# Attention keys tiled at multiples of 128, with unnormalised probabilities and output rows scaled by reciprocal sums

## The edit

Queries stay tiled at 0, 37, 165, 293, 421; keys and values are now tiled at 0, 128, 256, 384, 512, the last key tile being 37 wide. The probabilities are transposed as ScalarE leaves them. The 37 queries at the start of each aligned block lie across two tiles, so what was one transpose of a block becomes a 128-column transpose and a product of 37 rows with columns of the identity (the edges). Per pair, transposes go in three groups (key tile 0; 1 and 3; 2 with the edges) through three PSUM banks, and all transposed probabilities have their own place instead of two alternating buffers. GpSimd widens the reciprocal sums to 64 columns per head, PE transposes them, ScalarE copies the result to the output's place, and VectorE multiplies the output by it. GpSimd takes over the upper part of the weight split, and the lower part overwrites the raw piece. The projection of K moves next to that of Q, and scores of query tile 1 span 166 columns instead of 256. The diff, cut to its core:

```diff
+KSTART = [128 * j for j in range(NT)]
+KSIZE = [min(128, T - 128 * j) for j in range(NT)]
+EDGE = T - KSTART[-1]
+KSPAN = T + EDGE
+KBACK = KSPAN - 128
+SHARE0 = 2 * 128 + NT * EDGE
+TGROUPS = [(0,), (1, 3), (2,)]
+
...
+        turn_banks = [turned[0], turned[1], y_first]
...
+            def probT(h, j, lo, hi):
+
+                at = KSPAN * j if h == 0 else T + KBACK * (NT - 1 - j)
+                return shared[0:KSIZE[j], at + lo:at + hi]
+
+            edges = [shared[:, 0:NT * KSPAN].rearrange("p (k n) -> p k n", k=NT)[:, :, 0:EDGE],
+                     shared[:, T:T + NT * KBACK].rearrange("p (k n) -> p k n", k=NT)[:, :, 0:EDGE]]
...
-                    def norm(b, p):
-
-                        for k, i in enumerate(DOWNWARD):
-
-                            pool.wait_ge(share_done, (b * NPAIR + p) * NT + k + 1)
-                            for h in [h for h in range(2) if (i, h) in BY_POOL]:
-                                rows = prob[0:SIZE[i], p % 2, h, P_AT[i]:P_AT[i] + SEEN[i]]
-                                nc.gpsimd.tensor_tensor(
-                                    rows, rows, share[0:SIZE[i], p % 2, i, h:h + 1].to_broadcast(
-                                        [SIZE[i], SEEN[i]]), ALU.mult).then_inc(norm_done, 1)
-
                     def split_lower(b, p):
                         if p == 0:
                             pool.wait_ge(zero_out, 32)
                         for k in range(2):
+                            pool.wait_ge(es_in[k], (b * NPAIR + p) * 16 + 16)
+                            pool.sem_inc(passed_pool, 1)
+                            nc.gpsimd.tensor_copy(es_hi[:, k, :], es_raw[:, k, :]).then_inc(es_hi_done, 1)
                             pool.wait_ge(es_hi_done, (b * NPAIR + p) * 2 + k + 1)
-                            nc.gpsimd.tensor_tensor(es_lo[:, k, :], es_raw[:, k, :], es_hi[:, k, :].bitcast(F32),
+                            nc.gpsimd.tensor_tensor(es_raw[:, k, :].bitcast(F32R), es_raw[:, k, :], es_hi[:, k, :].bitcast(F32),
                                                     ALU.subtract).then_inc(es_lo_done, 1)
+
+                    def widen(b, p):
+
+                        for k, i in enumerate(DOWNWARD):
+                            pool.wait_ge(share_done, (b * NPAIR + p) * NT + k + 1)
+                            pool.sem_inc(passed_pool, 1)
+                            nc.gpsimd.tensor_copy(wide[0:SIZE[i], i, :].rearrange("p (h n) -> p h n", h=2),
+                                                  share[0:SIZE[i], p % 2, i, :].unsqueeze(2).to_broadcast([SIZE[i], 2, 64])
+                                                  ).then_inc(wide_done, 1)
...
-                        parts = [(0, HT), (HT, TP)] if wide else [(0, max(n, 256) if i else n)]
+                        parts = [(0, HT), (HT, TP)] if wide else [(0, n)]
...
-                    def turn_p(b, p, j):
+                    def turn_p(b, p, group):
                         at_pair = b * NPAIR + p
                         for h in range(2):
-                            pe.wait_ge(turn_done[h], 1 + at_pair * NTURN + j)
-                            for i in reversed(range(max(j, 1), NT)):
-                                if j == 0 and i in (NT - 1, 1):
-
-                                    if (min(i, 2), h) == BY_DVE:
-                                        pe.wait_ge(norm_dve_done, at_pair + 1)
-                                    else:
-                                        pe.wait_ge(norm_done, at_pair * len(BY_POOL) + BY_POOL.index((min(i, 2), h)) + 1)
-                                    pe.sem_inc(passed_pe, 1)
-                                at = (i - max(j, 1)) * 128
-                                mm = nc.tensor.transpose(
-                                    turned[h][0:SIZE[j], at:at + 128],
-                                    prob[:, p % 2, h, P_AT[i] + START[j]:P_AT[i] + START[j] + SIZE[j]],
-                                    ident[:, :])
+                            item = 2 * group + h
+                            into = turn_banks[item % 3]
+                            if item == 0:
+                                pe.wait_ge(y_done, 1 + at_pair)
+                                pe.sem_inc(passed_pe, 1)
+                                pe.wait_ge(turn_done[0], 1 + at_pair * NTURN)
+                                pe.sem_inc(passed_pe, 1)
+                                pe.wait_ge(turn_done[1], 1 + at_pair * NTURN)
+                                pe.sem_inc(passed_pe, 1)
+                            elif item == 2:
+                                pe.wait_ge(y_done, 1 + at_pair)
+                            elif item >= 3:
+                                pe.wait_ge(turn_done[(item - 3) % 2], 1 + at_pair * NTURN + (item - 3) // 2 + 1)
+                            at = 0
+                            for j in TGROUPS[group]:
+                                for i in reversed(range(j + 1, NT)):
+                                    if j == 0 and i in (NT - 1, 1):
+
+                                        pe.wait_ge(exp_done, at_pair * NS + 2 * DOWNWARD.index(min(i, 2)) + 2)
+                                        pe.sem_inc(passed_pe, 1)
+                                    mm = nc.tensor.transpose(
+                                        into[:, at + (i - j - 1) * 128:at + (i - j) * 128],
+                                        prob[:, p % 2, h, P_AT[i] + KSTART[j]:P_AT[i] + KSTART[j] + 128],
+                                        ident[:, :])
+                                at += (NT - 1 - j) * 128
+                            if item == 4:
+                                pe.wait_ge(turn_done[1], 1 + at_pair * NTURN + 2)
+                                pe.sem_inc(passed_pe, 1)
+                                pe.wait_ge(wide_done, (at_pair + 1) * NT)
+                                pe.sem_inc(passed_pe, 1)
+                                for i in DOWNWARD:
+                                    shares = turned[0][:, START[i] - T0:START[i] - T0 + 128] if i else (
+                                        turned[1][:, SHARE0:SHARE0 + T0])
+                                    nc.tensor.transpose(shares, wide[0:SIZE[i], i, :], ident[0:SIZE[i], 0:SIZE[i]])
+                            if group == NTURN - 1:
+                                pe.wait_ge(exp_done, (at_pair + 1) * NS)
+                                pe.sem_inc(passed_pe, 1)
+                                for k in range(NT):
+                                    j = NT - 1 - k if h else k
+                                    rows = SIZE[j]
+                                    mm = nc.tensor.matmul(
+                                        into[0:EDGE, at + k * EDGE:at + (k + 1) * EDGE],
+                                        prob[0:rows, p % 2, h, P_AT[j] + KSTART[j]:P_AT[j] + KSTART[j] + EDGE],
+                                        ident[0:rows, rows - EDGE:rows], start=True, stop=True)
                             mm.then_inc(turn_ready[h], 1)
-
-                    def turn_first(b, p):
-
-
-                        pe.wait_ge(y_done, 1 + b * NPAIR + p)
-                        pe.wait_ge(norm_done, (b * NPAIR + p + 1) * len(BY_POOL))
-                        pe.sem_inc(passed_pe, 1)
-                        for h in range(2):
-                            mm = nc.tensor.transpose(y_first[0:T0, 128 + 64 * h:128 + 64 * h + T0],
-                                                     prob[0:T0, p % 2, h, 0:T0], ident[0:T0, 0:T0])
-                        mm.then_inc(first0_ready, 1)
                     def weigh(b, p, j):
                         at_pair = b * NPAIR + p
                         if j == 0:
                             pe.wait_ge(y_done, 1 + at_pair)
-                        at = START[max(j, 1)] - T0
                         for h in range(2):
-                            pe.wait_ge(turn_done[h], 1 + at_pair * NTURN + j + 1)
-                        if j == 0:
+                            pe.wait_ge(turn_done[h], 1 + at_pair * NTURN + (NTURN if j else 1))
+                        if j in (0, NT - 1):
                             pe.sem_inc(passed_pe, 1)
+                        lo = max(KSTART[j], T0)
                         for h in range(2):
                             cols = slice(p * 128 + 64 * h, p * 128 + 64 * h + 64)
-                            mm = nc.tensor.matmul(y_text[64 * h:64 * h + 64, at:512], v[0:SIZE[j], j, cols],
-                                                  probT[0:SIZE[j], j % 2, h, 0:512 - at],
+                            mm = nc.tensor.matmul(y_text[64 * h:64 * h + 64, lo - T0:512], v[0:KSIZE[j], j, cols],
+                                                  probT(h, j, lo - KSTART[j], T - KSTART[j]),
                                                   start=(j == 0), stop=(j == NT - 1))
                         mm.then_inc(pv_done, 1)
                     def weigh_first(b, p):
-                        pe.wait_ge(first0_done, b * NPAIR + p + 1)
```

(193 more changed lines are left out.)

16 lines of the change are left out of this document (4 added, 12 removed).

## The computation

```python
a = jnp.einsum('nhtd,nhsd->nhts', q, k) * scale
causal = jnp.arange(t)[:, None] < jnp.arange(t)[None, :]
a = jnp.where(causal[None, None, :, :], -jnp.inf, a)
a = jax.nn.softmax(a, axis=3)
y = jnp.einsum('nhts,nhsd->nthd', a, v).reshape(n, t, -1)
return y @ w_o
...
h = h + _L0_attn_ref(_layernorm(h, axis=-1), ...)
h = h + _L0_ffn_ref(_layernorm(h, axis=-1), ...)
```

## Baseline

| what | value |
|---|---|
| time, median of 3 runs | 947.58 us (946.05 to 950.75) |
| profiled execution, its own time | 950.31 us |
| its span | 948.6 us |
| PE busy | 854.0 us (90%) |
| PEld busy | 652.3 us (69%) |
| DVE busy | 540.0 us (57%) |
| ACT busy | 432.6 us (46%) |
| POOL busy | 384.0 us (40%) |
| mean granted clock of PE | 0.945 |
| PE busy from 100 to 260 us | 152.58 us |
| PE busy from 260 to 460 us | 191.31 us |
| PE busy from 460 to 660 us | 190.90 us |

### Profiler output for the unedited kernel

The page is one execution under the profiler, slowest core; times in us unless marked ns, Lnnn a source line. Parts: engine busy times, 40 slices in busy tenths (PEclk is TensorE's granted clock), DMA queues, the critical chain, the costliest instruction groups (busy, mean ns, idle before and its releaser), DMA issues. The chain is left out here.

```text
span 948.6 us, 19393 instructions
## 1 busy us (share of the span) xinstructions
PE 854.0 (90%) x5952; PEld 652.3 (69%) x5952; DVE 540.0 (57%) x1562; ACT 432.6 (46%) x1188; POOL 384.0 (40%) x460
## 2 busy tenths in 40 slices
PE   4999999989999998999999999998079998999992
PEld 3766666777666686666668767747078887888882
DVE  2776666745666664666767566645643443444441
ACT  2357767505767631777671466751003322223220
POOL 1045646303646420556550233421153444455541
PEclk9999999999999997999999999989558999999997
DMA  9503232311233311232421000001782666543334
GB/s 223 158 2 121 81 134 91 101 61 39 98 125 99 113 57 61 68 123 79 134 82 59 21 2 2 1 1 45 259 288 46 178 178 178 146 88 59 55 47 115
DMA packets 57346, 90.52 MB, mean 95 GB/s; under 512 B 5974, under 2 KB 27080, under 8 KB 57192
## 3 DMA queue, kind: packets, MB, share of 16 engines
q1 hardware_dynamic: 49176, 78.16, 25.1%
q0 software_dynamic: 8064, 11.02, 6.9%
HBM read 53.11 MB, written 37.68 MB: 96 GB/s over the span
## 5 line engine op out<-in xcount | busy, mean ns | idle before, releaser
L406 POOL TENSOR_TENSOR prob<-prob,share 128x549 f32<-128x549 f32 (+4 forms) x288 | 188.1, 676 | 296.2 <-DVE share L910 292.0
L716 ACT ACTIVATE prob<-prob,low 128x549 f32<-128x549 f32 (+4 forms) x320 | 169.2, 530 | 29.0 <-DVE low L904 26.2
L904 DVE CUSTOM_DVE_ANT_0 prob<-work,mask 128x552 f32<-128x552 f32 (+4 forms) x320 | 133.1, 459 | 38.9 <-PE work L544 33.9
L564 PE MATMUL turned<-ident,prob 128*128 128x128 f32 (+1 forms) x896 | 138.1, 285 | 4.3 <-DVE shared L928 2.0
L593 PE MATMUL y_text<-shared,v_mem 37*64 37x512 f32 (+4 forms) x640 | 133.2, 494 | 0.0
L564 PEld LDWEIGHTS turned<-ident,prob 128*128 128x128 f32 (+1 forms) x896 | 99.9, 136 | 34.0 <-issue 22.8
L726 ACT ACTIVATE shared<-turned 37x512 f32<-37x512 f32 (+4 forms) x160 | 74.6, 466 | 91.1 <-PE turned L564 90.0
L1210 POOL DMA_INDIRECT ysum<-yb,row x42 | 66.5, 1583 | 109.3 <-DMA ysum<-yb,row 87.5
L544 PEld LDWEIGHTS work<-qk_hi 64*128 64x128 f32 (+1 forms) x384 | 34.1, 171 | 91.4 <-DVE low L904 43.7
L864 DVE TENSOR_TENSOR qk_lo<-work,qk_hi 128x552 fp32r<-128x552 f32 x64 | 46.9, 732 | 85.3 <-ACT qk_hi L697 85.3
L481 PE MATMUL work<-xhi,weights_a 128*128 128x276 f32 x256 | 81.7, 319 | 11.7 <-issue 6.9
(11 more groups left out here) (190 smaller groups left out, 1809.0 us busy)
## 6 DMA issues: line engine op xcount, KB each, us to landing
ring<-wsplit SPq DMA_DIRECT2D x16, 1536.0 KB, 9.3
wsplit<-es_hi SPq DMA_DIRECT2D x48, 256.0 KB, 2.1
wsplit<-es_lo SPq DMA_DIRECT2D x48, 256.0 KB, 2.4
shared<-_L_ffn_kernel_gating_EDF SPq DMA_DIRECT2D x16, 256.0 KB, 2.8
shared<-in_L_ffn_kernel_up_EDF SPq DMA_DIRECT2D x16, 256.0 KB, 2.9
shared<-in_L_ffn_kernel_down_EFD SPq DMA_DIRECT2D x16, 256.0 KB, 2.9
out<-ysum SPq DMA_DIRECT2D x1, 2196.0 KB, 8.9
acc<-in_txt SPq DMA_DIRECT2D x4, 512.0 KB, 8.8
```

Source lines behind the costliest of these rows:

```text
L406: nc.gpsimd.tensor_tensor(rows, rows, share[0:SIZE[i], p % 2, i, h:h + 1].to_broadcast([SIZE[i], SEEN[i]]), ALU.mult).then_inc(norm_done, 1)
L564: mm = nc.tensor.transpose(turned[h][0:SIZE[j], at:at + 128], prob[:, p % 2, h, P_AT[i] + START[j]:P_AT[i] + START[j] + SIZE[j]], ident[:, :])
L716: nc.scalar.activation(rows, rows, ACT.Exp, scale=-1.0, bias=low[0:SIZE[i], p % 2, i, h:h + 1], accum_out=total[0:SIZE[i], p % 2, i, h:h + ...
L904: nc.vector.tensor_tensor_reduce(dst, src, m, 1.0, 3.0e38, ALU.add, ALU.min, low[rows, p % 2, i, h:h + 1]).then_inc(unit_free, 1)
```

## On the chip

Run time went down by 1.4%.

The changed kernel takes 933.97 us (median of 4 runs, 932.31 to 935.58) against 946.99 us: a ratio of 0.9855, 95% interval 0.9819 to 0.9891, so 13.0 us or 1.4% faster. The profiled execution took 932.31 us. The two profiled executions lie further apart (spans of 948.6 and 930.6 us, 18.0 us): the one of the kernel before, at 950.31 us, lies near the top of that kernel's range (946.05 to 950.75 us), so sums read from the traces come out larger than 13.0 us.

A forecast was written before the change was run, and what follows sets the result against it. TensorE was taken to set attention's pace at 14.7 us per head pair; a 0.25 us net saving plus 0.2 us from handovers, times 32, gave 14 us, plus 1 us for the first pair: 933 us, range 912 to 954 us.

The forecast's parts named there:

- TensorE's own work: TensorE in attention: 0.25 us net less work plus 0.2 us from handovers per pair, times 32: 14 us, all on the path.
- the first pair: Start of attention: the first pair no longer waits for GpSimd, worth 1 us.
- fewer transposes: TensorE, per pair: ten transposes go, 28 become 20 and two small ones of the first tile; minus 1.2 us.
- narrower value products: TensorE, per pair: value products shrink from 1792 to 1428 columns per head; minus 0.75 us.
- the spread sums: TensorE, per pair: five added transposes spread the sums; plus 0.5 us at 0.10 us each.
- fewer handovers: TensorE and the copying engines, per pair: fewer, larger groups mean fewer handovers; an estimated 0.2 us more gained.
- edge products: TensorE, per pair: ten small float32 products added for the 37-wide edges; about plus 1.2 us.
- should keep up: ScalarE keeps exponentials at 5.3 us per pair but drops the weight split, so it should keep up.
- The rival: Attention pairs: late copies and edge products at 0.2 us add 18 us, giving 965 us; slower had chance 0.22.
- GpSimd's normalisation: GpSimd in attention: 188 us busy, runs beside TensorE; taking it away frees little by itself.

## Review

### Why the time was forecast rightly, and for which reasons

The forecast was 933 us and the kernel took 933.97 us. That the total came so close is luck. The forecast took 14 us from TensorE's own work and 1 us from the first pair; the runs show about 5 us for the first and nothing for the second, and the larger part came from ScalarE's queue, which the sum held at nothing.

**TensorE's own work went the way it was priced, but is the smaller part.** The forecast had 0.25 us less per pair from fewer transposes and narrower value products against the spread sums and the edges, plus 0.2 us from fewer handovers, and let 32 pairs carry it: 14 us. The last batch, where no weight split runs, shows this part alone: a pair of heads, from its last value product to the next pair's, went from 14.08 to 13.91 us, 0.17 us and not 0.45. From start to start on TensorE, per pair of that batch:

| | before, us | after, us | forecast change | measured |
|---|---|---|---|---|
| transposes of probabilities (30 before, 20 after) | 3.70 | 2.67 | -1.2 | -1.03 |
| value products on the text columns | 3.76 | 2.78 | -0.75 | -0.98 |
| transposes that spread the sums | 0 | 0.71 | +0.5 | +0.71 |
| edge products | 0 | 1.18 | +1.2 | +1.18 |
| projections, scores, first tile; forecast for handovers | 6.62 | 6.57 | -0.2 | -0.05 |

Two of the forecast's prices were lengths of rows, which overlap the next row: four transposes took 0.59 us from start to start and not 0.66, and 512 columns for both heads 1.01 us and not 1.08. Neither moves the sum by more than a few hundredths. The value products gained more than their columns. Before, stretches of 128, 256, 384 and 512 columns took 0.37, 0.58, 0.79 and 1.01 us, so 0.21 us per 128 columns; the 364 columns saved are then an estimated 0.60 us, and the other 0.38 us goes with three stretches in place of five, a saving of the kind that the forecast expected of fewer handovers.

The last row hides what the forecast left out: scores, projections and the first tile's product themselves fell by 0.41 us (narrower scores of tile 1, fewer switches), but a new wait of 0.36 us came in ahead of Q's projection. The new order ends a pair with the scores of tiles 1 and 0, and Q's projection then needs the banks that VectorE has yet to mask. With the scores of tile 1 moved ahead of one value product this wait was gone and the kernel took 926.89 us, 7.1 us less; per pair 0.21 us came of it, because the value products, cut two and two instead of three and one, took 0.14 us more.

**The main cause was ScalarE's queue at the start of a pair, which the forecast did not price: with the split's upper part taken off ScalarE and nothing else changed, the old kernel gained 7.7 us.** The forecast said only that ScalarE drops the weight split and should keep up; whether ScalarE had been keeping up before was not asked. It had not. In the 24 pairs that run beside a weight split, ScalarE made the split (1.14 us) and copied the output before Q's upper part and the first copies of transposed probabilities. VectorE waited 1.96 us for Q's upper part instead of 1.02, and TensorE's second group of transposes took 1.33 us instead of 0.96. Such a pair, where it doesn't also hold the next batch's transposes (an ordinary pair), took 14.60 us against 14.08 us without a split. After the change it takes 14.02 us: of 0.58 us, 0.17 is TensorE's work and 0.41 is what stands beside the first three batches, 0.35 of it shown to be the split on ScalarE. The pair with the next batch's transposes went from 17.09 to 15.65 us, and with the split moved alone to 16.03 us.

Over the stretch from the first pair's end to the last one's, 569.08 to 549.36 us, this is the ledger: about 4.8 us if 28 pairs gained 0.17 us each, about 7.9 us more in 18 ordinary pairs beside a split, 3.9 us in the three pairs with transposes. The other 3.1 us fell at one change of batch (2.4 us) and in the last pair, and were not followed up; the granted clock of the last pair's stretch was 0.78 before and 0.88 after, so some of it may be no gain of the change. The ledger is that of two executions, which lie 18.0 us apart; the medians differ by 13.0 us.

Runs show that this is a cause and not only a coincidence. The old kernel with nothing changed but the upper part of the split on GpSimd took 940.55 us against 948.25, ordinary pairs 14.25 us, and the second group of transposes was back at 0.97 us. That gain is net of 1.2 us in one pair of each of three batches, where GpSimd now came late with the next batch's reciprocal roots. With ScalarE's split made twice, ordinary pairs took 1.34 us more and the pairs of the last batch nothing. And with the split put back on ScalarE in the new order, the kernel took 935.9 us and ordinary pairs kept 14.02 us; only the pairs with transposes lost 1.0 us. So it isn't the split's engine that counts but its place. The new order has K's projection ahead of the transposes and the output's copy out of the pair's start, so ScalarE stands idle 0.5 and 0.9 us ahead of the two upper parts, and the split fits in; which of the two moves does more was not separated. The Trainium skill says in "Trainium Architecture — The Big Picture" (Inside one NeuronCore) that each engine runs its own instruction stream and meets the others only at semaphores; these traces agree, since a copy that nobody near it needs made VectorE wait 0.94 us longer and TensorE's transposes take 0.37 us longer by standing in the wrong place of ScalarE's stream.

**The rival did not happen.** The slower case wanted edge products at 0.2 us each; they took 0.12 us (0.59 us for five). It also wanted the copies of the large groups to come late, behind masks and exponentials, and hold TensorE. TensorE's waits in the trace after have one for such a copy, 0.9 us, once; the wait of 0.36 us per pair named above is for the masks themselves.

**GpSimd's normalisation was rightly taken as beside the path, but the first pair's 1 us has no row.** 188 us of GpSimd's work fell away and it idles 368.5 us ahead of the widening; the pairs of the last batch, which lost the normalisation too, gained 0.17 us in all. TensorE had waited for GpSimd's probabilities 0.3 us, once, in the whole trace before, and not in the first pair, from which the forecast took 1 us for such a wait.

**Left open.** The first pair's last product came 2.4 us later than before (72.5 instead of 70.0 us). That start varies between traces, from 70.0 to 72.0 us with the old order and from 71.3 to 72.5 us with the new one, and was not followed up. Nor was the last 0.11 us by which pairs beside a split are longer than others in the changed kernel, nor the 0.13 to 0.16 us that such pairs of the old kernel lose around the last scores, with the split on ScalarE or off it.

### What to carry to other kernels

Where one stage runs with and without some side work, compare its length in both: the last batch pointed at 0.52 us per pair without a run. Then take the side work out alone, since the stage may differ in more than one thing: the split on ScalarE was 0.35 us of the 0.52. An engine that is busy only 46% of the span can still set the pace at one place of the loop, so when work leaves an engine, look at what stood behind it in its queue, not at its busy share. And when an order is regrouped, look at its seam: what the first product of the next round waits for should be begun well before the round ends, or the wait is paid every time (0.36 us per pair here).

### What the runs showed of the hardware

The same waits can go with different clocks. With the split made twice (one run), most pairs took 15.9 us at a granted clock of 1.00. Some, with the same waits of about 1.06 and 0.24 us on TensorE, showed 0.82 over their stretch and took 18.9 to 19.3 us. Read 2 us at a time, the clock of one such pair was 1.00 up to 284.6 us, through the wait of 1.06 us, then 0.93, then 0.50 from 286.6 to 292.6 us while TensorE worked without a gap, and 1.00 again from 294.6 us. Value products of 512 columns took 1.98 us in the slow part and 1.08 us elsewhere. The Trainium skill, "TensorE: Matmul & The Clock Gate" (What's actually happening), has two levels, 2.4 and 1.2 GHz; 1.00 and 0.50 are these two, and a mean of 0.82 is a stretch partly at each. These traces don't tell why one pair fell and its neighbour did not.

GpSimd's copy of 128x512 elements to fp32r took 0.61 us in the changed kernel, no longer than ScalarE's 0.61 us for the same with the split made twice. Small float32 products are not paced by their columns alone: five edge products of 37 columns (ten instructions) took 0.59 us, while five transposes of widened sums, four of them with 128 columns, took 0.71 us.
